# Exchanging the operands of the 74-row tile and moving it from the end to the ninth place

**Profile.** One profiled execution on the slowest core, in us unless ns is written; L12 is line 12 of the kernel. 1 busy time (PEld: TensorE's weight loads), 2 busy tenths in 40 slices (PEclk: granted clock), 3 DMA queues, 4 the chain that ended last, 5 costly groups with the idle time before them and its releaser, 6 DMA issues.

```text
span 233.2 us, 3165 instructions
## 1 busy us (share of the span) xinstructions
PE 227.9 (98%) x1145; PEld 190.4 (82%) x1145; DVE 163.8 (70%) x293; ACT 79.0 (34%) x166; POOL 145.4 (62%) x152
## 2 busy tenths in 40 slices
PE   7999999999999999999999999999999999999993
PEld 2788888888888888888888888888888888876792
DVE  2899996427986198970980799599599537349584
ACT  5566765205403922020491081063045022020011
POOL 0036999864891598920177888788779769412350
PEclk9999999999999999999999999999999999999998
DMA  7999999649987369805605104104100100000300
GB/s 241 397 333 335 387 322 370 193 140 304 379 228 259 120 196 326 311 1 161 246 1 152 23 6 146 28 6 139 30 11 0 28 17 0 11 11 5 71 17 9
DMA packets 13631, 34.74 MB, mean 149 GB/s; under 512 B 3981, under 2 KB 7290, under 8 KB 13620
## 3 DMA queue, kind: packets, MB, share of 16 engines
q1 hardware_dynamic: 11620, 32.04, 39.6%
q0 software_dynamic: 1808, 2.37, 4.6%
q10 hardware_dynamic: 192, 0.21, 0.3%
HBM read 33.65 MB, written 0.96 MB: 148 GB/s over the span
## 4 chain that ended last, share of the span: by engine, by line
POOL 31%; issue 14%; ACT 3%; DMA 1%; DVE 1%; POOLq 1%; ACTq 0%; DVEq 0%
POOL keep L886 18%; POOL at_lo L872 4%; POOL at_lo L875 3%; ACT at_hi L350 2%; POOL at_raw L824 2%; POOL at_raw L858 1%; POOL at_hi L825 1%; DMA keep<-y_right_dram,top_at 1%; POOL at_hi L827 1%; ACT at_raw L341 1%; POOL at_raw L862 1%; POOLq L63 0%; POOL at_raw L866 0%; DVE h L795 0%; ACT std L369 0%
## 5 line engine op out<-in xcount | busy, mean ns | idle before, releaser
L470 PE MATMUL ps<-b_hi,at_hi 128*128 128x512 f32 (+4 forms) x336 | 86.2, 361 | 0.0
L470 PE MATMUL ps<-b_lo,at_hi 128*128 128x512 f32 (+5 forms) x280 | 75.0, 362 | 0.0
L470 PE MATMUL ps<-b_hi,at_lo 128*128 128x512 f32 (+5 forms) x280 | 74.8, 361 | 0.0
L470 PEld LDWEIGHTS ps<-b_hi,at_hi 128*128 128x128 f32 (+1 forms) x336 | 57.8, 183 | 10.3
L886 POOL DMA_INDIRECT keep<-y_dram,top_at x40 | 43.2, 1079 | 22.1 <-issue 11.1
L470 PEld LDWEIGHTS ps<-b_lo,at_hi 128*128 128x128 f32 (+1 forms) x280 | 48.2, 183 | 8.5
L470 PEld LDWEIGHTS ps<-b_hi,at_lo 128*128 128x128 f32 (+1 forms) x280 | 48.3, 183 | 8.4
L657 DVE SCALAR_TENSOR_TENSOR keep<-a_ring,row_vec 128x1354 bf16<-128x1354 f32 (+1 forms) x22 | 39.2, 1782 | 17.4 <-DMA row_vec<-vec_dram 12.7
L341 ACT ACTIVATE at_raw<-at_raw,b_scale 128x128 f32<-128x128 f32 x87 | 26.3, 390 | 31.0 <-DMA at_raw<-in_adj_t 31.0
L775 DVE SCALAR_TENSOR_TENSOR h<-keep,coef,h 128x64 f32<-128x64 f32 (+1 forms) x42 | 15.5, 368 | 26.4 <-DMA keep<-y_dram,top_at 24.9
L350 ACT ACTIVATE at_hi<-at_raw 128x768 fp32r<-128x768 f32 x8 | 6.8, 847 | 56.6 <-POOL at_raw L862 43.4
(11 more groups left out here) (125 smaller groups left out, 211.4 us busy)
## 6 DMA issues: line engine op xcount, KB each, us to landing
a_ring<-in_adj SPq DMA_DIRECT2D x26, 677.0 KB, 6.3
at_raw<-in_adj_t SPq DMA_DIRECT2D x8, 768.0 KB, 5.3
row_vec<-vec_dram SPq DMA_DIRECT2D x3, 677.0 KB, 3.9
at_raw<-in_pairs SPq DMA_DIRECT2D x11, 128.0 KB, 6.5
a_ring<-in_adj_tail SPq DMA_DIRECT2D x2, 677.0 KB, 7.8
a_ring<-in_adj SPq DMA_DIRECT2D x3, 338.5 KB, 3.4
at_raw<-in_adj_t SPq DMA_DIRECT2D x12, 64.0 KB, 6.3
keep<-y_dram,top_at POOLq DMA_INDIRECT x40, 2.5
```

The costliest lines, as they stand in the source:

```text
L470: mm = nc.tensor.matmul(ps[0:w, base + c:base + c + cw], left[:, b, k, 0:w], right[:, k, c:c + cw], start=(k == 0 and n == 0), stop=(k == ...
```

**Timings so far.**

| | before |
|---|---|
| time, median of 3 runs | 235.37 us (234.79 to 235.85) |
| profiled execution | 235.04 us, span 233.2 us |
| granted TensorE clock, mean | 0.996 |
| PE busy | 227.9 us (98%), 1145 instructions |
| VectorE (DVE) busy | 163.8 us (70%) |
| GpSimd (POOL) busy | 145.4 us (62%) |
| ScalarE (ACT) busy | 79.0 us (34%) |
| chain that ended last, by engine | POOL 31%, issue 14%, ACT 3% |

**Computes.**

```python
def reference(x, adj, theta, W, b):
    k = 4
    A = adj / sqrt(d)[:, None] / sqrt(d)[None, :]          # d: row sums of adj
    t = sigmoid(theta)
    P = I + t[0] * A + t[1] * (A @ A)
    S = P / sqrt(d2)[:, None] / sqrt(d2)[None, :]          # d2: row sums of P
    rank = argsort(argsort(-S, axis=-1), axis=-1)
    S = S * where(rank < k, 1.0, 0.0)                      # the 4 largest of each row stay
    return layernorm(x + (S @ x) @ W.T + b)
```

**Modification.** The 74-row tile becomes the ninth in order (TILE); the tiles of rows 1024 and 1152 follow it, so the last tile has 128 rows. For the 74-row tile the operands are exchanged: a 128-column block of the matrix (b_hi or b_lo) is the stationary operand, and the tile's own factor (at_hi and at_lo side by side, 74 + 74 columns, or at_hi alone, 74 columns) streams. In each of ten steps there are eleven matmuls of 148 columns and eleven of 74, in the two tail steps eleven of 74. Their result is the tile turned round, in eleven blocks, with two parts in PSUM that are still to be added: ScalarE copies one part to SBUF, VectorE adds the other (add_short, after the mix of the eighth tile), and TensorE turns the eleven sums back by transposes (turn_short), which stand behind the third step of the tenth tile. The loop over tiles has one turn (two tiles) fewer and the two tiles after it are written out. The closing work of the last tile is on 128 rows instead of 74. The diff is cut; what is left out replaces the tile's number by its place in TILE, or its 74 rows by 128.

```diff
+    SHORT = T - 3
+    TILE = [*range(SHORT), T - 1, *range(SHORT, T - 1)]
+    PAIR = 2 * LAST
...
+    def raw_at(c):
+        return [0, 1, 2, 6][c // 3] * BANK + c % 3 * PAIR
...
+        short_raw = a_ring[:, 3, 0:T * LAST].rearrange("p (c i) -> p c i", i=LAST)
...
+        whole = ps[:, 0:SET].rearrange("p (n w) -> p n w", w=BANK)[:, :, 0:3 * PAIR].rearrange(
+            "p n (c h i) -> p n c h i", c=3, h=2)
+        short_parts = [(short_raw[:, 0:9, :].rearrange("p (n c) i -> p n c i", c=3), whole[:, :, :, 0, :],
+                        whole[:, :, :, 1, :])]
+        for c in range(9, T):
+            p, at = rows(c), raw_at(c)
+            short_parts.append((short_raw[0:p, c, :], ps[0:p, at:at + LAST], ps[0:p, at + LAST:at + PAIR]))
...
-            return [m] if m < T - 1 else [X, Y]
+            return [TILE[m]] if m != SHORT else [X, Y]
...
             for m in range(T - 1):
                 b = m % 2
+                if m == SHORT:
+                    act.wait_ge(raw_done, 1)
+                    for part, high, low in short_parts:
+                        nc.scalar.activation(part, low, ACT.Copy).then_inc(raw_copied, 1)
...
-            with pe.Fori(0, (T - 3) // 2) as i:
+            with pe.Fori(0, (SHORT - 2) // 2) as i:
...
+            def short_products():
+
+                for k in range(K):
+                    if k == 0:
+                        pe.wait_ge(lo_head, SHORT - 1)
+                    if k == HEAD:
+                        pe.wait_ge(lo_tail, SHORT - 1)
+                    for c in range(T if k < KW else 0):
+                        p, at = rows(c), raw_at(c)
+                        both = at_split[:, k:2 * K + k + 1:2 * K, 0:LAST]
+                        nc.tensor.matmul(ps[0:p, at:at + PAIR].rearrange("p (h i) -> p h i", h=2),
+                                         b_hi[:, k, c * 128:c * 128 + p], both, start=(k == 0 and c % 3 == 0), stop=False,
+                                         skip_group_check=True)
+                    right = b_lo if k < KW else b_hi
+                    for c in range(T):
+                        p, at = rows(c), raw_at(c)
+                        mm = nc.tensor.matmul(ps[0:p, at:at + LAST], right[:, k, c * 128:c * 128 + p], at_hi[:, 0, k, 0:LAST],
+                                              start=False, stop=(k == K - 1), skip_group_check=True)
+                mm.then_inc(raw_done, 1)
+
+            def turn_short():
+
+                pe.wait_ge(raw_summed, 3)
+                for c in range(T):
+                    p = rows(c)
+                    mm = nc.tensor.transpose(ps[0:LAST, c * 128:c * 128 + p], short_raw[0:p, c, :], ident[0:p, 0:p])
+                mm.then_inc(tile_done, 1)
+
+            pe.wait_ge(evacuated, SHORT - 1)
+            short_products()
+
+            pe.wait_ge(evacuated, SHORT)
+            pe.wait_ge(lo_head, SHORT)
+            pe.wait_ge(lo_tail, SHORT)
+            for k in range(K):
+                mm = step(1, 128, k, SET)
+                if k == TURN_AT:
+                    turn_short()
+            mm.then_inc(tile_done, 1)
 
             pe.wait_ge(evacuated, T - 2)
             pe.wait_ge(lo_tail, T - 2)
             for n, (c, cw) in enumerate(LAST_CHUNKS):
                 for k in range(K):
-                    mm = step(0, LAST, k, LAST_BANKS[n] * BANK - c, [(c, cw)])
+                    mm = step(0, 128, k, LAST_BANKS[n] * BANK - c, [(c, cw)])
                 mm.then_inc(chunk_done, 1)
...
-                    mm = nc.tensor.transpose(result[:, t * LAST:t * LAST + LAST], source[:, t * 128:t * 128 + 128],
-                                             ident[0:LAST, 0:LAST])
+                    mm = nc.tensor.transpose(result[:, t * 128:t * 128 + 128], source[:, t * 128:t * 128 + 128],
+                                             ident)
...
+            def add_short():
+
+                for n, (part, high, low) in enumerate(short_parts):
+                    dve.wait_ge(raw_copied, 3 if n else 1)
+                    nc.vector.tensor_tensor(part, high, part, ALU.add).then_inc(raw_summed, 1)
...
             rank(T - 4)
             mix(T - 5)
             mix(T - 4)
+            add_short()
             rank(T - 3)
             mix(T - 3)
             rank(T - 2)
...
-                p = 128 if m < T - 1 else PICKS
                 for j in range(TOP):
                     a = j if m < T - 1 else TOP - 1 - j
-                    pool.indirect_dma_start(picked[0:p, m % GS, j, :], None, y_dram if m < T - 1 else y_right_dram,
-                                            bass.IndirectOffsetOnAxis(top_at[0:p, m, a:a + 1], 0)
+                    pool.indirect_dma_start(picked[:, m % GS, j, :], None, y_dram if m < T - 1 else y_right_dram,
+                                            bass.IndirectOffsetOnAxis(top_at[:, m, a:a + 1], 0)
                                             ).then_inc(gathered[m % GS] if m < T - 1 else last_picked[j], 16)
...
             sp.wait_ge(normed, T - 2)
+            sp.dma_start(out[0:SHORT * 128, :].rearrange("(t p) c -> p t c", p=128), h[:, 0:SHORT, :]).then_inc(stored, 16)
+            sp.dma_start(out[(T - 1) * 128:N, :], h[0:LAST, T - 1, :]).then_inc(stored, 16)
+            for m in (T - 2, T - 1):
+                t = TILE[m]
+                sp.wait_ge(normed, m + 1)
+                sp.dma_start(out[t * 128:t * 128 + 128, :], h[:, t, :]).then_inc(stored, 16)
```

More of the change, by code:

```diff
@@ L49, in program @@
     EVEN = 64
-    STORED = 38
     CLOSING = 768
-    PICKS = 80
+    TURN_AT = 2
     Y_SPLIT = T // 2
@@ L72, in program @@
         at_flat = sb("at_raw", [128, 2 * K * 128])
-        at_hi = sb("at_hi", [128, 2, K, 128], f32r)
-        at_lo = sb("at_lo", [128, 2, KW, 128], f32r)
+        at_split = sb("at_split", [128, 2 * K + 2 * KW, 128], f32r)
+        at_hi = at_split[:, 0:2 * K, :].rearrange("p (b k) i -> p b k i", b=2)
+        at_lo = at_split[:, 2 * K:, :].rearrange("p (b k) i -> p b k i", b=2)
         a_ring = sb("a_ring", [128, RING, N])
@@ L130, in program @@
         unread = keep[:, 0:PICKED].bitcast(mybir.dt.bfloat16)[:, 0:N]
[L132 to L135, removed]
+        final = a_ring[:, 0, CLOSING + 8:CLOSING + 8 + CUT]
+        closing = a_ring[:, 0, CLOSING:CLOSING + 8 + CUT]
+        rest = a_ring[:, 0, 0:CUT]
+        final_t = a_ring[:, 1, 0:FINAL * 128]
         y_keep = a_ring[:, 2, 0:FINAL * C]
[L137 to L141, removed]
+        parts_up = a_ring[:, 0, BANK:BANK + 2 * C]
+        short_raw = a_ring[:, 3, 0:T * LAST].rearrange("p (c i) -> p c i", i=LAST)
+        weight_t = a_ring[:, 3, 0:FINAL * 128]
+        final_t_ps = ps[:, SET:SET + FINAL * 128]
+        rest_t_ps = ps[:, SET + BANK:SET + BANK + FINAL * 128]
+        final_ps = ps[:, SET + 2 * BANK:SET + 2 * BANK + C]
         y_dram = nc.dram_tensor("y_dram", [N, C], f32, kind="Internal").ap()
@@ L182, in program @@
         plain_ready, parts_scaled = sem("plain_ready"), sem("parts_scaled")
+        raw_done, raw_copied, raw_summed = sem("raw_done"), sem("raw_copied"), sem("raw_summed")
         mixed, h_stats, h_moments = sem("mixed"), sem("h_stats"), sem("h_moments")
         std_ready, rstd_ready, normed, stored = sem("std_ready"), sem("rstd_ready"), sem("normed"), sem("stored")
+        whole = ps[:, 0:SET].rearrange("p (n w) -> p n w", w=BANK)[:, :, 0:3 * PAIR].rearrange(
[5 more added lines that the diff above has]
+            short_parts.append((short_raw[0:p, c, :], ps[0:p, at:at + LAST], ps[0:p, at + LAST:at + PAIR]))
         block = ctx.enter_context(nc.Block())
@@ L245, in load_at @@
                 sp.wait_ge(lo_tail, max(m - 3, 1))
-                sp.dma_start(at_raw[:, m % 2, :, :], adj_t[m]).then_inc(at_in[m % 2], 16)
+                sp.dma_start(at_raw[:, m % 2, :, :], adj_t[TILE[m]]).then_inc(at_in[m % 2], 16)
             def spread(i):
@@ L333, in scaled_blocks @@
             def scaled_blocks(m):
-                return (K - 1) * (m - 2) - (1 if m == T - 1 else 0)
+                return (K - 1) * (m - 2) - (1 if m >= SHORT else 0)
             def scale_blocks(m):
@@ L361, in _ @@
                     act.wait_ge(ranked, m - QS + 1)
-                nc.scalar.activation(q[:, m % QS, :], ps[:, b * SET:b * SET + N], ACT.Copy,
-                                     scale=d[:, m:m + 1]).then_inc(evacuated, 1)
+                p, t = rows(TILE[m]), TILE[m]
+                nc.scalar.activation(q[0:p, m % QS, :], ps[0:p, b * SET:b * SET + N], ACT.Copy,
+                                     scale=d[0:p, t:t + 1]).then_inc(evacuated, 1)
                 if m + 3 < T:
@@ L366, in deviation @@
             def deviation(lo, hi):
-                p = rows(hi - 1)
                 act.wait_ge(h_moments, hi)
-                nc.scalar.activation(std[0:p, lo:hi], mean_var[0:p, lo:hi, 1], ACT.Sqrt, bias=eps[0:p, :]
+                nc.scalar.activation(std[:, lo:hi], mean_var[:, lo:hi, 1], ACT.Sqrt, bias=eps[:, :]
```

(91 more changed lines are left out.)

**Estimate beforehand.** TensorE was taken to set the end. Waiting for the sums, then transposes and products, put the tenth tile's end +3.9 us later; with 1 us for the clock and 0.8 us for closing: 241.0 us, range 238.0 to 244.5.

**Outcome.** New time over old: 1.0463, so slower.

| | before | after |
|---|---|---|
| time, median | 235.13 us (234.79 to 235.85, 4 runs) | 246.07 us (244.48 to 247.85, 4 runs) |
| ratio | | 1.0463, 95% interval 1.0384 to 1.0542 |
| profiled execution, span | 233.2 us | 246.0 us |
| PE busy | 227.9 us, 1145 instructions | 239.9 us, 1302 instructions |

The change makes the kernel slower by 4.6%. The profiled execution after is the slowest of its four (247.85 us), with a mean granted clock of 0.986; the fastest (244.48 us) had a mean of 1.000.

The account below looks back on a forecast made before the run.

Parts of the forecast that it names:

- Direction: Whole kernel: slower with chance 0.87, faster 0.09, within half a per cent 0.04.
- the forecast's own terms: Whole kernel, no wait at the turn: 3.5 us saved less 1.3 us transposes and 0.3 us closing; faster, chance 0.09.
- The price of a short matmul: Short 74-row tile: 242 matmuls at 62 to 70 ns, 15 to 17 us instead of 19.7, about 3.5 us saved.
- A wait of 6 us at the turn: Tenth tile, before the transposes: TensorE arrives at 188.3 and stands about 6 us until VectorE has the sums.
- The lag of the gathers and of the mix: Eighth tile: VectorE's mix waits for GpSimd's late gathers, whatever TensorE's pace; two earlier tail blocks add about 0.6 us.
- The sums: VectorE, after mixing the eighth tile: three additions take some 1.5 us and are ready near 194.6.
- The eleven transposes: Tenth tile, after the wait: TensorE turns the short tile back in about 1.3 us.
- The clock: After TensorE's wait at the turn: clock at half, 1 us estimated for its return.
- The closing: End of the kernel: 0.8 us for closing work on 128 rows and a later mix of the ninth tile.

**Why the prediction was right in the direction and wrong in the reason.**

The main cause of the loss is the width of the stationary operand, most likely by its load. Exchanging the operands made 128-column blocks of the matrix stationary for streams of only 148 and 74 columns, and a 128-column block takes longer than such a stream. The changed kernel ran these 242 matmuls at 104 to 112 ns each at full clock, 26.8 us for a tile that takes 19.8 us with the factor stationary. With stationary blocks of 74 columns, and the number of matmuls and their streams kept, they took 64 and 76 ns and the tile 16.8 us; with 74 columns more in 110 of the streams, a step of 22 matmuls took the same 2.37 us. That the width sets the pace is shown by these runs. That it does so by the load, and not by the rows of PSUM that a matmul writes, is argued: under a stream of 256 columns the width makes no difference (118 ns with 74 columns, 119 ns with 128), as it would if the next block is loaded during the stream. The Trainium skill, page "TensorE: Matmul & The Clock Gate", section "LDWEIGHTS (loading the stationary operand)", has a load cost its columns divided by 1.2, in ns, whatever its rows; as an estimate that is 106.7 ns for 128 columns and 61.7 ns for 74. The traces agree with it within some 5 ns: under the last 128 streamed columns of the last tile, where all blocks have the same width, it is 112 ns for 128 columns and 67 ns for 74.

Point by point:

- **Direction: right, but not by the way forecast.** Slower was forecast with a chance of 0.87, and the time rose from 235.13 to 246.07 us. The forecast was 241.0 us, with a range up to 244.5 us; the measured time lies 1.6 us above it. The forecast loss hung on a wait of TensorE that did not occur; without it the forecast's own terms gave 233.5 us, faster than before. For the changed kernel the right direction is therefore luck in part. With narrow blocks, where the assumed price holds, the wait did occur and the kernel took 243.63 us, slower too.
- **The price of a short matmul: wrong, and this is the step that failed.** 62 to 70 ns was taken from the last 128 columns of the last tile, 32 matmuls in a window of 2.00 us (from start to start they take 67 ns). The stationary operand there had 74 columns, so this was the price of 74 stationary columns and not of a short stream; that a matmul is paid by its streamed columns, as the prediction had it, holds for the long streams only (256 columns: 118 ns with 74 stationary columns, 119 ns with 128). With 128 stationary columns the same chunk takes about 112 ns a matmul. The short tile was put at 15 to 17 us, 3.5 us saved; it took 26.8 us, 7.0 us lost (about 0.85 us of it by half clock).
- **A wait of 6 us at the turn, where eleven transposes bring the short tile back: did not happen in the changed kernel.** It rested on a short tile of 16 us. The lag of the gathers and of the mix was read rightly: the statistics of that mix ended at 193.4 us, forecast 193.1. The sums were forecast near 194.6 us and were ready at 195.78, because they waited last for ScalarE's copies of a short tile that itself ended only at 193.66. TensorE came still later (201.65 us), so that the sums had been waiting for it. That the wait is real for a fast short tile was shown with 74-column blocks: TensorE stood 3.69 us at the turn. So there are two limits, one behind the other, and the prediction named the second.
- **The eleven transposes: right.** 1.3 us was forecast, 1.15 us measured.
- **The clock: the size was too small, and the reason another.** 1 us was put down for a clock that falls after a wait. With narrow blocks that happened: the clock was granted in full during the wait of 3.7 us and at half behind it. In the changed kernel's profiled execution the clock was at half (the 1.2 GHz level) from about 192 to 199 us with no idle time of TensorE at all, after 25 us of short matmuls. That costs 2.5 us in the tenth tile and about 0.85 us (half of the 1.75 us at half clock) in the ninth. The run with a mean clock of 1.000 took 244.48 us, 3.4 us less than the profiled one (247.85 us at 0.986), which is about that sum; the other two lie between (245.63 us at 0.993, 246.52 us at 0.992). By the same comparison the clock cost the median about 1.6 us.
- **The closing: too small.** 0.8 us was put down for work on 128 rows and a later mix; it was 1.75 us. 1.4 us of it is the last tile's 128-column chunk, which now has 128 stationary columns; the forecast has no term for that, as it priced a short matmul without its stationary width. With the order alone changed, and no exchange, the kernel took 237.18 us, 2.0 us above the 235.20 us that the kernel before took beside it.

The exchange with its transposes and sums therefore costs the greater part, about 9 us (246.07 less 237.18), and the full tile in the last place about 2 us.

**What to carry to other kernels.**

In these traces a matmul of the split products took about the longer of two times: that of its streamed columns (118 to 119 ns for 256, with 74 or 128 stationary ones) and that of its stationary columns (67 ns for 74, 112 ns for 128, under a stream of 128). When operands are exchanged to stream fewer columns, price the operand that becomes stationary from a row with the same number of stationary columns; a row with a narrower one gives too low a price. The busy share of the weight loads does not tell which of the two times counts. It was 100% in the changed kernel's ninth tile, where more streamed columns made no difference, but also in the chunk of 256 streamed columns of the kernel before (the loads are the third number, behind the length and the matmuls):

```profile
220.20:223.80 3.60, 3.60 (x33) 3.60 (x32) 3.35 (x8) 0.48 (x4) 0.61 (x1) 1.00 0.03 7
```

There, 128 streamed columns instead of 256 over the same 74 stationary ones brought the matmul from 118 to 67 ns.

**What the runs showed of the hardware that was not expected.**

- With 128 stationary columns (ten blocks of eleven in the first three figures) the pace hardly depends on a short stream: 104 ns with 74 columns, 112 ns with 148 in turn with them, 108 ns when all stream 148, and 112 ns with 128 columns. The Trainium skill, page "TensorE: Matmul & The Clock Gate", section "Back-to-back issue gap", states that the spacing of load and matmul pairs is set by both, and gives about 81 ns for a stream of 128 columns. By that, the traces agree on the rule and not on the figure: for 128 streamed columns 67 ns with 74 stationary columns and 112 ns with 128; the measurement decides.
- These prices are those of the split products, whose operands are float32r. The eleven transposes, on float32 data with 74 stationary and 128 streamed columns, took about 102 ns each at full clock (201.65 to 202.77), where split products of the same shape took 67 ns. And near the start of the changed kernel, 22 float32 matmuls with 64 rows, 64 streamed columns and mostly 128 stationary ones, alternating between the two halves of the rows, took 64 ns each (1.40 us). Which of these differences counts was not tested.
- The granted clock fell to half in the profiled execution of the changed kernel while TensorE was busy without a gap. The mean clocks of its four runs were 0.986, 1.000, 0.992 and 0.993, so the fall does not come alike in every run; in the profile with 148 columns in all full steps it did not come (1.00 through the same stretch). What makes it fall was not isolated.
